# Routed experts: combine weights spread by transfers through DRAM rows instead of matmuls

**Profile.** One profiled execution on the slowest core, in us unless ns is written; L12 is line 12 of the kernel. 1 busy time (PEld: TensorE's weight loads), 2 busy tenths in 40 slices (PEclk: granted clock), 3 DMA queues, 4 the chain that ended last, 5 costly groups with the idle time before them and its releaser, 6 DMA issues. The chain is left out here.

```text
span 4192.0 us, 60171 instructions
## 1 busy us (share of the span) xinstructions
PE 3493.3 (83%) x21245; PEld 2147.2 (51%) x21300; DVE 2929.2 (70%) x6340; ACT 1915.0 (46%) x3511; POOL 1602.0 (38%) x1066
## 2 busy tenths in 40 slices
PE   5999998969999944777378888888859999999757
PEld 3676675647777642544223333333326666666423
DVE  7888886657777645333279999999975666666475
ACT  2555555326656511222166666666622223222365
POOL 2311111522211002888477777777740000000162
PEclk9999999989999956999689999999989999999868
DMA  6333331024444241333322222212210000000001
GB/s 148 93 89 90 87 89 26 1 68 100 100 100 103 65 130 19 43 43 44 83 71 66 66 71 71 68 64 78 65 67 1 1 1 1 1 1 1 10 1 41
DMA packets 196476, 237.44 MB, mean 57 GB/s; under 512 B 37554, under 2 KB 148884, under 8 KB 185925
## 3 DMA queue, kind: packets, MB, share of 16 engines
q1 hardware_dynamic: 162260, 212.31, 18.9%
q0 software_dynamic: 22528, 17.32, 3.2%
q10 hardware_dynamic: 11392, 3.97, 0.5%
HBM read 176.83 MB, written 55.51 MB: 55 GB/s over the span
## 5 line engine op out<-in xcount | busy, mean ns | idle before, releaser
L574 DVE TENSOR_REDUCE a_Mx<-a_Sx 128x2 f32<-128x512 f32 (+1 forms) x1024 | 589.7, 617 | 172.6 <-PE a_Sx L626 126.6
L2170 POOL TENSOR_TENSOR a_inp<-a_dtu,a_Bs 128x1024 f32<-128x1024 f32 x256 | 604.9, 2385 | 94.5 <-DVE a_h L2334 93.2
L2334 DVE TENSOR_TENSOR_SCAN a_h<-a_dA,a_inp 128x1024 f32<-128x1024 f32 x256 | 584.1, 2282 | 5.6 <-ACT a_dA L2262 5.6
L2424 PE MATMUL a_Y<-a_hc,g_ident 128*128 128x512 f32 x1024 | 524.3, 638 | 8.1 <-DVE a_hc L2344 8.0
L347 POOL TENSOR_TENSOR a_rest<-a_qk,a_parts 128x512 f32<-128x512 f32 x64 | 75.3, 1177 | 917.0 <-ACT a_parts L399 917.0
L2262 ACT ACTIVATE a_dA<-a_dtA,a_A 128x512 f32<-128x512 f32 x512 | 331.3, 682 | 174.8 <-DVE a_h L2334 174.1
L1986 ACT ACTIVATE f_sg<-f_GB 128x512 f32<-128x512 f32 x272 | 162.5, 597 | 513.0 <-PE f_GB L2036 512.8
L413 ACT ACTIVATE a_Pr<-a_SA 128x512 f32<-128x512 f32 x512 | 305.0, 596 | 167.8 <-DVE a_SA L524 79.1
L623 PE MATMUL a_Sx<-att_Kp,att_Qp 96*128 96x256 bf16 (+1 forms) x2048 | 345.5, 261 | 42.8 <-DMA a_bmax<-a_lines 18.2
L1931 DVE TENSOR_TENSOR f_sg<-f_sg,f_UB 128x512 f32<-128x512 f32 x256 | 175.9, 687 | 283.5 <-PE f_CB L2043 256.4
L2069 PEld LDWEIGHTS f_OUT<-f_wd,f_hm 128*128 128x128 f32 x2176 | 286.3, 192 | 91.2 <-issue 82.1
(11 more groups left out here) (448 smaller groups left out, 7218.0 us busy)
## 6 DMA issues: line engine op xcount, KB each, us to landing
a_Bs<-a_brows SPq DMA_DIRECT2D x256, 256.0 KB, 3.3
att_Qp<-a_packing SPq DMA_DIRECT2D x192, 192.0 KB
att_Kp<-a_packing SPq DMA_DIRECT2D x192, 192.0 KB
a_packing<-a_parts SPq DMA_DIRECT2D x64, 384.0 KB
a_packing<-a_parts SPq DMA_DIRECT2D x64, 128.0 KB
g_x<-x SPq DMA_DIRECT2D x8, 512.0 KB, 7.4
f_sum<-g_x SPq DMA_DIRECT2D x1, 4096.0 KB, 12.3
f_w<-L_w SPq DMA_DIRECT2D x2, 2048.0 KB
```

Of the source, the lines that this page charges most:

```text
L574: nc.vector.tensor_reduce(Mx[(k + 2 - (j < LATE)) % 2][:, t, 2 * jj:2 * jj + 2], Sx[t][:, 0:2 * wd].rearrange("p (h q) -> p h q", h=2), AX ...
L2170: nc.gpsimd.tensor_tensor(inp[n % Q][:], dtu[k][:], Bs[n % Q][:].unsqueeze(1).to_broadcast([P, CH, GT]), ALU.mult).then_inc(s["mulB"], 1)
L2334: nc.vector.tensor_tensor_scan(h[n % 2][:].rearrange("p c q -> p (c q)"), dA[m % 2][:].rearrange("p c q -> p (c q)"), inp[n % Q][:].rearra ...
L2424: nc.tensor.matmul(Y[c][:], ident[:], hc[n % Q][:, c], start=(n == 0), stop=(n == N - 1))\
```

**Old kernel.**

| what | value |
|---|---|
| time, median of 3 runs | 4181.79 us (4180.95 to 4183.27) |
| profiled execution: its time, its span | 4193.78 us, 4192.0 us |
| TensorE (PE) busy in the span | 3493.3 us (83%) |
| VectorE (DVE) busy | 2929.2 us (70%) |
| GpSimd (POOL) busy | 1602.0 us (38%) |
| PE busy between 3200 and 3900 us, inside the stage | 698.3 of 700 us |
| pair's spread matmul f_CB, 3100 to 3600 us | 146 times, 383 ns each by the modelled end |
| GpSimd's four subtractions, same stretch | 1150 to 1153 ns each, 10 times each |

**Computes.**

```python
def _L2_ffn_ref(hidden_states, router_weight, e_score_bias, gate_up_proj, down_proj, shared_gate_w, shared_up_w, shared_down_w):
    H, E, I, TOP_K, IS = 128, 32, 64, 6, 128
    x = xf = hidden_states.reshape(-1, H)    # 8192 rows of 128 here
    shared_out = silu(x @ shared_gate_w.T) * (x @ shared_up_w.T) @ shared_down_w.T
    routing_weights = softmax(xf @ router_weight.T, axis=-1)
    _, top_idx = top_k(routing_weights + e_score_bias, TOP_K)
    top_w = take_along_axis(routing_weights, top_idx, axis=-1)
    top_w = top_w / clip(top_w.sum(axis=-1, keepdims=True), NORM_MIN)
    combine = zeros((T, E)).at[arange(T)[:, None], top_idx].add(top_w)
    gate, up = split(einsum('th,eih->tei', x, gate_up_proj), 2, axis=-1)
    y = einsum('tei,ehi->teh', silu(gate) * up, down_proj)
    return einsum('teh,te->th', y, combine) + shared_out
    # inputs and outputs are float32; the kernel adds this to x
```

**Change tried.** The combine weights are kept once, in float32, as 32 rows instead of 96. ScalarE copies them out of PSUM, the sync engine's queue stores them in DRAM (`crows`), and for each pair two transfers read one row of 512 values each and write it to 64 partitions of one of five buffers `Cs`. VectorE multiplies by `Cs` where it multiplied by CB. The spread matmul, its constants `sel` and GpSimd's part are gone.

```diff
-        sel = sc.sb("sel", [3 * E, PAIRS, P], BF16)
-        comb = sc.sb("comb", [P, G, 3, E])
-        cf, cr = sc.sb("cf", [3 * E, GT]), sc.sb("cr", [3 * E, GT])
-        c2 = sc.sb("c2", [3 * E, GT], BF16)
-        cb = [sc.sb(f"cb{i}", [3 * E, GT], BF16) for i in range(2)]
+        comb = sc.sb("comb", [P, G, E])
+        NC = 5
+        cf = [sc.sb(f"cf{i}", [E, GT]) for i in range(2)]
+        Cs = [sc.sb(f"Cs{i}", [P, GT]) for i in range(NC)]
-        CB, M0 = sc.ps("CB", [P, GT]), sc.ps("M0", [P, GT])
+        M0 = sc.ps("M0", [P, GT])
+        crows = nc.dram_tensor(name + "_crows", [2, E, GT], F32, kind="Internal").ap()
...
         @block.sync
...
+            def store(b, j):
+                wait(sp, s["ct_read"], b + 1)
+                sp.dma_start(crows[j], cf[j][:]).then_inc(s["c_out"], 16)
+
+            def spread(g, j, q):
+                m = g * PAIRS + q
+                if m >= NC:
+                    last = m - NC
+                    wait(sp, s["mul_done"], last // PAIRS * NQ + last % PAIRS + 1)
+                for half in range(2):
+                    sp.dma_start(Cs[m % NC][64 * half:64 * half + 64, :],
+                                 bass.AP(crows.tensor, (j * E + 2 * q + half) * GT, [[0, 64], [1, GT]]))\
+                        .then_inc(c_in[m % NC], 16)
+
+            store(0, 0)
+
+            def step(g, j, q, more, nxt):
+                if q == 0:
+                    wait(sp, s["c_out"], 16 * (g + 1))
+                if q < PAIRS:
+                    spread(g, j, q)
+                elif more:
+                    store(g + 1, 1 - j)
+
+            by_group(sp, step, GROUPS, NQ)
...
         @block.vector
...
-                for i in range(3):
-                    nc.vector.tensor_tensor(comb[:, :, i], gt[:], top[:].unsqueeze(2).to_broadcast(wide),
-                                            ALU.mult).then_inc(s["comb_ready"], 1)
+                nc.vector.tensor_tensor(comb[:], gt[:], top[:].unsqueeze(2).to_broadcast(wide),
+                                        ALU.mult).then_inc(s["comb_ready"], 1)
...
-                    wait(v, s["mseq"], g * PAIRS + (q + 1))
-                    nc.vector.tensor_tensor(hm[k][:], sg[k][:], CB[:], ALU.mult).then_inc(s["mul_done"], 1)
+                    m = g * PAIRS + q
+                    wait(v, s["mseq"], m + 1)
+                    wait(v, c_in[m % NC], 32 * (m // NC + 1))
+                    nc.vector.tensor_tensor(hm[k][:], sg[k][:], Cs[m % NC][:], ALU.mult).then_inc(s["mul_done"], 1)
...
-        @block.gpsimd
-        def _(pool):
-            def split(b, j):
...
         @block.scalar
...
-                wait(act, s["c_ready"], 2 * b)
-                wait(act, s["u_mm"], b * NQ - NQ)
-                nc.scalar.activation(cf[:], M0[0:3 * E, :], ACT.Copy).then_inc(s["ct_read"], 1)
-                nc.scalar.activation(cb[j][:], M0[0:3 * E, :], ACT.Copy).then_inc(s["ct_read"], 1)
+                wait(act, s["c_out"], 16 * (b - 1))
+                nc.scalar.activation(cf[j][:], M0[0:E, :], ACT.Copy).then_inc(s["ct_read"], 1)
...
         @block.tensor
...
-                last = nc.tensor.matmul(UB[k][:], wu[:, q], xnT[j][:], start=True, stop=True)
-                if q < PAIRS:
-                    if q == 0:
-                        wait(pe, s["c_ready"], 2 * g + 2)
-                    wait(pe, s["mul_done"], n)
-                    last = nc.tensor.matmul(CB[:], sel[:, q], cb[j][:], start=True, stop=True)
-                last.then_inc(s["u_mm"], 1)
+                nc.tensor.matmul(UB[k][:], wu[:, q], xnT[j][:], start=True, stop=True).then_inc(s["u_mm"], 1)
```

More of the change, by code:

```diff
@@ L1831, in routed_experts @@
         UB = [sc.ps(f"UB{i}", [P, GT]) for i in range(2)]
-        CB, M0 = sc.ps("CB", [P, GT]), sc.ps("M0", [P, GT])
+        M0 = sc.ps("M0", [P, GT])
+        crows = nc.dram_tensor(name + "_crows", [2, E, GT], F32, kind="Internal").ap()
         OUT = [sc.ps(f"OUT{i}", [P, G, D]) for i in range(2)]
-        names = ("loaded weights zeroed xn_ready xn_used xt_ready lg_mm rseq exp_in exped comb_ready ct_mm ct_read cseq c_ready "
+        names = ("loaded weights zeroed xn_ready xn_used xt_ready lg_mm rseq exp_in exped comb_ready ct_mm ct_read c_out "
                  "g_mm u_mm silu mseq mul_done down_mm added").split()
         s = {n: sc.sem(n) for n in names}
+        c_in = [sc.sem(f"c_in{i}") for i in range(NC)]
         block = ctx.enter_context(nc.Block())
-        loads = [(wr, "wr"), (bias, "bias"), (fresh, "fresh"), (sel, "sel")]
+        loads = [(wr, "wr"), (bias, "bias"), (fresh, "fresh")]
         NR = 16
@@ L2012, in turn @@
                 wait(pe, s["xn_ready"], b * G + G)
-                wait(pe, s["ct_read"], 2 * b)
+                wait(pe, s["ct_read"], b)
                 for t in range(G):
@@ L2025, in turn_weights @@
             def turn_weights(b):
-                wait(pe, s["comb_ready"], 3 * b + 3)
+                wait(pe, s["comb_ready"], b + 1)
                 wait(pe, s["xt_ready"], b + 1)
                 for t in range(G):
-                    last = nc.tensor.transpose(M0[0:3 * E, t * P:t * P + P],
-                                               comb[:, t].rearrange("p i e -> p (i e)"), ident[:])
+                    last = nc.tensor.transpose(M0[0:E, t * P:t * P + P], comb[:, t], ident[:])
                 last.then_inc(s["ct_mm"], 1)
@@ L2076, in routed_constants @@
 def routed_constants():
[L2077 to L2080, removed]
     fresh = np.ones((P, G, 32), np.float32)
     fresh[:, :, 0] = 0.0
-    return {"sel": sel, "fresh": fresh}
+    return {"fresh": fresh}
 def state_space(nc, res, name, w):
@@ L2491, in l2_ffn @@
     w = {n: a["L2f_" + n] for n in "wr bias wg wu wd".split()}
-    routed_experts(nc, res, "f5", {**w, "sel": a["c_sel"], "fresh": a["c_fresh"]})
+    routed_experts(nc, res, "f5", {**w, "fresh": a["c_fresh"]})
 def padded(a, rows, cols):
```

**Forecast.** The prediction took TensorE alone to set the pace in the routed-expert stage, busy 99.79 of 100 us. It summed 4182 - 55 + 3 = about 4130 us, range 4123 to 4146.

**After the run.** Change in run time: -1.4%.

| | before | after |
|---|---|---|
| time, median of 4 runs each, us | 4181.64 (4180.95 to 4183.27) | 4122.3 (4118.95 to 4123.32) |
| ratio | | 0.9856, 95% interval 0.9843 to 0.9869 |
| profiled execution: time, span, us | 4193.78, 4192.0 | 4123.32, 4121.5 |

The change made the kernel 59.3 us faster, 0.7 us more than the low end of the predicted range allowed; of its four runs only the slowest, 4123.32 us, lies inside the range. The two profiled executions differ by more, 70.5 us. From that reciprocal to the end the two traces take 1075.2 and 1016.8 us.

What follows compares the result with a forecast made beforehand.

Steps and rivals of the forecast that it cites:

- Matmul out, 55 us less, pitch 2.61 us: Steady part: removing the spread matmul, 0.22 us in each of 256 pairs, saves about 55 us; pitch 2.83 to about 2.61.
- VectorE's routing has 0.22 us less to hide in, 1 or 2 us more: Pairs where VectorE also does routing: its delay has 0.22 us less to hide in, 1 or 2 us more in all.
- The transfers are hidden; if not, 4300 us: Each pair's 256 KB hides behind five buffers; without overlap, pitch 3.3 us, kernel about 4300; slower by over 0.2%: chance 0.05.
- At the start, a store and a spread of 6 us in place of four GpSimd subtractions, about 2 us more: Stage's start: a store and first spread, about 6 us, replace four GpSimd subtractions, adding about 2 us.

**Why the prediction was right in the main term and wrong at the start.**

The main cause is the spread matmul's own time on TensorE. The stage was bound by TensorE, which was busy 99.8 of 100 us, and each of 256 pairs held it 0.22 us for the matmul that spread the combine weights. With that matmul put back alone into the changed kernel, its result unused, the kernel took 4175.9 us against 4122.3; with 240 of the 256 left out of the kernel before and no transfers added, it took 4133.4 against 4181.6.

Point by point:

- *Matmul out, 55 us less, pitch 2.61 us.* Right. The pitch fell from 2.83 to 2.61 us. The part of the stage from its first down matmul to its last addition went from 796.0 to 744.9 us. This is 254 matmuls of 0.22 us, 55.9 us, less some 5 us of new delay.
- *VectorE's routing has 0.22 us less to hide in, 1 or 2 us more.* Right in mechanism, too small: in each of the 15 groups that route the next, the one pair that VectorE's routing holds up went from 3.05 to 3.15 us instead of falling by 0.22 us like the others, some 5 us in all; the waits that the profile lists there grew from 0.2 to 4.2 us. The kernel before without 240 of its matmuls shows the same 3.15 us and the same waits with no transfer in it, and with the matmul put back the listed waits are gone and the pair takes 2.93 us. So the shorter pitch makes them.
- *The transfers are hidden; if not, 4300 us.* Hidden. Halves of 128 KB landed 2.9 us after their issue, two for every pair of 2.61 us, overlapping; VectorE waited for one once, 2.2 us, in the first pair.
- *At the start, a store and a spread of 6 us in place of four GpSimd subtractions, about 2 us more.* This is the step that failed: the start became 6.7 us shorter (30.1 to 23.5 us from the norm factors' reciprocal to the first down matmul). Four things were missed.
  - The routing's first normalisation had waited for the 384 KB of spread constants. It starts 2.8 us sooner without them, and with that load alone put back 2.2 us came back. The prediction left this term out.
  - Before the first gate matmul VectorE multiplies the combine weights out once instead of three times: 12.2 us from the first normalisation instead of 12.7, 0.5 us less. This was left out too.
  - The two chains were compared by length alone, and their lengths were off. From the copy out of PSUM to VectorE's first multiply by the weights, copy, store and spread took 5.8 us (3121.64 to 3127.45), and copies, split and spread matmul 7.1 us (3136.91 to 3144.04): 1.3 us less, not 2 more.
  - The prediction didn't ask which engine each chain holds up. The split held up a matmul in the middle of TensorE's queue: TensorE stood for 2.7 us, and the second pair's gate and up came after that, at a granted clock of 0.57 between 3142.8 and 3146.2 us. The transfer holds VectorE, and TensorE made that gate and up meanwhile, and stood for 2.0 us only then, before the first down matmul. From the first gate to the first down matmul this took 6.8 instead of 10.2 us. With the first group's split cut short in the kernel before, and that load moved, the same stretch took 5.3 us and the kernel 4175.0 us. How much of the 3.4 us is the stand and how much the lower clock wasn't tested apart.

The sum as measured is 51.1 us in the steady part, 6.7 at the start and 0.7 behind the stage, 58.5 us from the traces, and 59.3 in the timed runs; the prediction had 52. The gain of the steady part came out 2 to 3 us smaller than predicted and that of the start nearly 9 us larger. The two errors partly cancelled; that the sum is only 7 us off is in part luck. The last 0.7 us wasn't traced to a cause; it is within the spread of the profiles, 248.4 to 249.8 us behind the stage.

**What to carry to other kernels.**

Where one engine is busy without a gap, an instruction taken off it is worth its start-to-start time, once for each time it runs; its busy time by the profile (here 383 ns) is not its price. Here 0.22 us times 256 came true but for some 5 us of delay that the shorter pitch uncovered, so ask which work on the next engine was only just hidden, and read the delay from starts, since waits counted from modelled ends show only part of it. And when a chain at the start is exchanged, ask on which engine's queue its wait stands and what stands behind it, and list every load that the first instruction waits for and that the change removes.

**What the runs showed of the hardware.**

- The matmul's price. A bfloat16 matmul of 512 columns cost 0.22 us from start to start at the full granted clock, while its modelled length was 0.38 us. Over the pairs between 3200 and 3800 us that no routing lengthens, the mean pitch is 2.830 us before and 2.610 after, so 0.220 us. The Trainium skill's page TensorE: Matmul & The Clock Gate, section "Wait — 56ns, not 53.3ns?", gives 215.7 ns from start to start for 512 columns on the warm array. The traces agree with it to 2 per cent.
- The clock at the start. These are windows of the kernel before (columns as in the window row above), then of the kernel after:

```profile
3135.80:3140.10 4.30, 4.30 (x8) 1.85 (x8) 0.95 (x4) 2.96 (x4) 2.04 (x2) 0.52 0.00 0
3140.20:3142.80 2.60, 0.00 (x0) 0.00 (x0) 0.00 (x0) 0.00 (x0) 2.41 (x3) 1.00 0.00 0
3142.80:3146.20 3.40, 3.38 (x6) 1.23 (x7) 1.37 (x2) 0.60 (x1) 0.00 (x0) 0.57 0.00 0
3146.60:3150.00 3.40, 3.34 (x18) 2.30 (x18) 1.38 (x2) 1.20 (x2) 0.00 (x0) 0.98 0.00 0
```

```profile
3120.60:3123.10 2.50, 2.50 (x6) 1.28 (x7) 0.94 (x4) 1.45 (x2) 0.00 (x0) 0.50 0.02 4
3123.10:3126.00 2.90, 2.90 (x7) 1.20 (x6) 0.69 (x1) 1.62 (x3) 0.00 (x0) 0.89 0.20 66
3126.00:3128.20 2.20, 0.17 (x2) 0.00 (x1) 0.75 (x2) 0.00 (x0) 0.00 (x0) 1.00 0.64 194
3128.20:3132.00 3.80, 3.80 (x22) 2.84 (x23) 1.63 (x3) 1.20 (x2) 0.00 (x0) 1.00 0.60 207
```

  The third number from the end is the granted clock, 0.50 for 1.2 GHz and 1.00 for 2.4 GHz. Before, TensorE worked 4.3 us at about half clock and stood 2.6 us for the split, where the row shows 1.00 with no matmul running; then it worked on at 0.57 for 3.4 us, and at 0.98 behind that. After, it worked without a pause and was at 0.89 in the next 2.9 us; it stood for 2.0 us only then, and the granted clock was 1.00 in the 2.2 us around that stand and in the 3.8 us behind it. The second pair's gate matmuls start 1.44 us before their up matmuls in the one case (3143.05 to 3144.49) and 0.85 us in the other (3124.29 to 3125.14).
- A VectorE multiply of 128x512 float32 took 692 ns with the spread weights in SBUF and 687 ns with them in PSUM: moving the operand out of PSUM made it no faster.
